# A two-convolution kernel: preparation of the second convolution moved forward, and the residual of jobs 38 to 46 added in DRAM by GpSimd DMAs

**Profiler page.** How to read it: one execution, slowest core, us unless ns; L and a number is a source line. 1 busy time by engine, 2 the same in 40 slices (tenths; PEclk the granted TensorE clock), 3 DMA queues, 4 the chain that set the end, 5 groups by cost and what they waited for, 6 DMA issues and landing times.

```text
span 484.2 us, 9355 instructions; the slowest of 8 cores (481.4 to 484.2 us)
## 1 busy us (share of the span) xinstructions
PE 424.1 (88%) x3096; PEld 402.7 (83%) x3096; DVE 402.9 (83%) x451; ACT 282.1 (58%) x498; POOL 311.9 (64%) x199
## 2 busy tenths in 40 slices
PE   0079999988988996999999997999999998878984
PEld 0069999988987996999899996999999998766773
DVE  5774479786769968999999998999999957869996
ACT  6351545768566555747765568486666453785530
POOL 9675384577567736688779776778777753813330
PEclk9999999999899998899999999899999998989998
DMA  7696969999999998999999999999979920361522
GB/s 189 153 205 157 240 182 173 206 201 204 192 222 185 214 207 198 225 188 217 217 207 222 192 218 183 189 254 188 181 138 245 193 48 3 69 198 31 173 117 114
DMA packets 124932, 86.36 MB, mean 178 GB/s; under 512 B 68452, under 2 KB 120804, under 8 KB 123732
## 3 DMA queue, kind: packets, MB, share of 16 engines
q1 hardware_dynamic: 124456, 85.74, 84.3%
q10 hardware_dynamic: 428, 0.02, 0.1%
HBM read 73.34 MB, written 12.40 MB: 177 GB/s over the span
## 4 chain that ended last, share of the span: by engine, by line
PE 35%; SPq 16%; DVE 15%; issue 14%; ACT 7%; POOL 7%; DMA 5%; DVEq 0%; ACTq 0%; POOLq 0%
PE acc L1298 35%; SPq L556 15%; DMA raw<-x 5%; DVE xt L1074 3%; DVE acc L1104 3%; POOL xt L731 2%; DVE raw L1125 2%; DVE x_lo L1084 1%; DVE yt L1115 1%; POOL xt L724 1%; DVE x_lo L1089 1%; ACT images L772 1%; POOL xt L728 1%; DVE part L1062 1%; POOL raw L741 1%
## 5 line engine op out<-in xcount | busy, mean ns | idle before, releaser
L1298 PE MATMUL acc<-x_hi,toep 128*112 128x224 f32 (+3 forms) x2064 | 413.5, 299 | 53.4 <-DVE x_lo L1084 40.4
L1298 PEld LDWEIGHTS acc<-x_hi,toep 128*112 128x112 f32 x2064 | 327.8, 186 | 70.0 <-issue 60.8
L1298 PE MATMUL acc<-x_lo,toep 128*112 128x224 f32 (+4 forms) x1032 | 309.2, 300 | 0.0
L1298 PEld LDWEIGHTS acc<-x_lo,toep 128*112 128x112 f32 x1032 | 192.4, 186 | 4.4
L798 ACT ACTIVATE x_hi<-xt 128x960 fp32r<-128x960 f32 (+1 forms) x48 | 57.7, 1203 | 71.4 <-POOL xt L729 59.3
L731 POOL TENSOR_TENSOR xt<-xt 128x960 f32<-128x960 f32 x24 | 54.4, 2266 | 59.8 <-DVE xt L1074 57.9
L724 POOL TENSOR_TENSOR xt<-xt 128x960 f32<-128x960 f32 x20 | 45.3, 2264 | 66.6 <-DVE xt L1074 66.6
L741 POOL TENSOR_TENSOR raw<-yt,raw 128x896 f32<-128x896 f32 x24 | 73.9, 3078 | 22.1 <-DVE yt L1115 21.6
L1089 DVE TENSOR_TENSOR x_lo<-xt,x_hi 128x960 fp32r<-128x960 f32 (+1 forms) x48 | 78.8, 1642 | 11.0 <-ACT x_hi L798 11.0
L772 ACT ACTIVATE images<-raw,norm 128x896 f32<-128x896 f32 x48 | 55.4, 1154 | 38.6 <-DVE xt L1074 36.4
L1104 DVE TENSOR_TENSOR acc<-acc,yt 128x896 f32<-128x896 f32 x48 | 51.8, 1079 | 19.3 <-PE acc L1298 17.6
(11 more groups left out here) (86 smaller groups left out, 198.8 us busy)
## 6 DMA issues: line engine op xcount, KB each, us to landing
toep<-padded SPq DMA_DIRECT2D x20, 460.0 KB
toep<-padded SPq DMA_DIRECT2D x24, 368.0 KB
toep<-padded SPq DMA_DIRECT2D x20, 390.0 KB
toep<-padded SPq DMA_DIRECT2D x24, 312.0 KB
out<-raw SPq DMA_DIRECT2D x5, 1344.0 KB, 6.1
toep<-padded SPq DMA_DIRECT2D x20, 310.0 KB
toep<-padded SPq DMA_DIRECT2D x24, 248.0 KB
toep<-padded SPq DMA_DIRECT2D x48, 117.0 KB
```

The lines of the kernel that those rows point to most:

```text
L1298: last = nc.tensor.matmul(dst, matrix(n, w, part), src[:, cols].rearrange("p (j b) -> p j b", b=B), start=(m == matrices[0][0] and part == ...
```

**Starting point.**

- time, median of 3 runs: 488.44 us (485.87 to 489.99)
- the profiled execution: 485.85 us, span 484.2 us on the slowest core
- spans of the 8 cores: 481.4 to 484.2 us
- busy share of the span: PE 88%, PEld 83%, DVE 83%, POOL 64%, ACT 58%
- DMA: 86.36 MB, mean 178 GB/s
- chain that ended last: PE 35%, SP's queue 16%, DVE 15%, issue 14%, ACT 7%, POOL 7%, DMA 5%

**Reference program.**

```python
# x (32, 192, 56, 56) float32; gn: group norm, 32 groups of 6 channels, no affine
x = x + conv31x31_depthwise(gn(x), weight) + bias          # padding 15
x = x + conv11x11_depthwise(gn(x), kernels)                # padding 5
# kernels: 11x11 taps per channel, made from 4 points (coord, radius, weights):
#   relu(1 - (|dy| + |dx|) / radius) for each point, weighted and summed
return x
```

**Patch.**

1. The 11x11 taps are laid out, summed and stored in jobs 0 and 1 (before: 1 to 4), both blocks of `toep2` are filled in job 2 (before: 5 and 6), and x halves 4 and 5 are loaded in jobs 2 and 3 (before: 7 and 9). `toep2` is zeroed in job 0.
2. The normalisation of group 2 (first convolution) is placed 4 jobs earlier, its statistics and those of group 3 are redistributed, and steps of normalisations are put elsewhere in the order of ACT and DVE.
3. In the tail, the rows in `raw` (input plus first convolution) of channels 14 to 22 are stored to `out` in jobs 38 to 42; for jobs 38 to 46 DVE writes the transposed image in the row order of `out`, its residual addition is gone, and GpSimd issues a DMA that adds the image to `out` in DRAM. `copy_middle` of job n+2 waits for that DMA of job n. Job 47 adds on DVE as before.

```diff
@@ -98,6 +98,16 @@
     return JOBS[n][0] == FIRST
+def accumulates(n):
+    return LAST_FIRST < n < len(JOBS) - 1
+def accumulated(n):
+    return sum(accumulates(k) and k % Y_RING == n % Y_RING for k in range(n))
 def ordinal(n):
     return JOBS[n][1] * CG + JOBS[n][2]
@@ -192,7 +202,7 @@
-NORM1_AT = {g: AT[(FIRST, g, 0)] - AHEAD - (1 if g == 1 else 2) for g in range(1, GROUPS)}
+NORM1_AT = {g: AT[(FIRST, g, 0)] - AHEAD - {1: 1, 2: 6, 3: 2}[g] for g in range(1, GROUPS)}
 NORM2_AT = {g: AT[(FIRST, g, CG - 1)] + (1 if g == 0 else 2) for g in range(GROUPS)}
 NORM_AT = {**{(FIRST, g): n for g, n in NORM1_AT.items()}, **{(SECOND, g): n for g, n in NORM2_AT.items()}}
 NORMS = [(FIRST, 0)] + sorted(NORM_AT, key=lambda x: NORM_AT[x])
@@ -203,7 +213,7 @@
 SPREAD = NORMS[1:]
-MEASURED_AHEAD = {1: (2, 2, 2, 1, 1, 1), 2: (4, 4, 3, 2, 1, 1), 3: (10, 8, 6, 4, 2, 1)}
+MEASURED_AHEAD = {1: (2, 2, 2, 1, 1, 1), 2: (4, 4, 3, 3, 2, 1), 3: (10, 6, 6, 4, 2, 1)}
 MEASURED_AT = {}
 for g, n in NORM1_AT.items():
     for c in range(CG):
@@ -213,7 +223,11 @@
 STORED_AT = {}
 for h in range(2, X_HALVES):
     STORED_AT.setdefault(AT[(SECOND, h // 2, CH * (h % 2) + CH - 1)] + 2, []).append(h)
-LOADED_AT = {1: [2], 2: [3], 7: [4], 9: [5]}
+LOADED_AT = {1: [2], 2: [3, 4], 3: [5]}
+STORED_AT = {n: [h for h in hs if 3 * h + CH - 1 < EARLY_SECONDS] for n, hs in STORED_AT.items()}
+RAW_STORED_AT = {}
+for k in range(EARLY_SECONDS - EARLY_SECONDS % CH, C - 1):
+    RAW_STORED_AT.setdefault(max(LAST_FIRST + 1 + (k - EARLY_SECONDS) // 2, AT[(SECOND, k // CG, k % CG)] + 2 if k < EARLY_SECONDS else 0), []).append(k)
 LAST = GROUPS - 1
 assert X_RING == 2 * LAST
 CHANNEL_STORED_AT = {AT[(SECOND, 0, c)] + 2: c for c in range(CG)}
...
@@ -628,22 +645,20 @@
                                 load_second(sp, N_EARLY + b, BAND_ORDER)
                     elif next_in_block(k) is not None:
                         load_second(sp, next_in_block(k), BAND_ORDER)
-                if n == 4:
+                if n == 1:
+                    sp.wait_ge(padded1_stored, 16 * 9)
+                for h in LOADED_AT.get(n, []):
+                    if h == X_RING - 2:
+                        sp.wait_ge(padded2_stored, 16 * 2)
+                        sp.wait_ge(toep2_zeroed, 1)
+                        for k in range(T_RING):
+                            load_second(sp, k, BAND_ORDER)
+                    load_x(h)
+                if n == 1:
                     sp.wait_ge(w2_lo_ready, 2)
                     for e, size in enumerate((f2.plane, size2)):
                         sp.dma_start(padded2[:, e * f2.plane:e * f2.plane + size], padded2_tile[QUARTER * e:QUARTER * e + C, 0:size]
                                      ).then_inc(padded2_stored, 16)
-                if n == 5:
-                    sp.wait_ge(padded2_stored, 16 * 2)
-                    sp.wait_ge(toep2_zeroed, 1)
-                    load_second(sp, 0, BAND_ORDER)
-                if n == 6:
-                    load_second(sp, 1, BAND_ORDER)
-                if n == 1:
-                    sp.wait_ge(padded1_stored, 16 * 9)
-                for h in LOADED_AT.get(n, []):
-                    load_x(h)
                 if n in CHANNEL_LOADED_AT:
                     c = CHANNEL_LOADED_AT[n]
                     h, at = 2 * LAST + c // CH, c % CH
@@ -655,20 +670,27 @@
                     sp.wait_ge(residual_added, AT[(SECOND, 0, c)] + 1)
                     sp.dma_start(dram_half(out, h, at, at + 1), raw_half(h, at, at + 1)).then_inc(out0_stored[c], 16)
                 for h in STORED_AT.get(n, []):
-                    if h < X_HALVES - 1:
-                        sp.wait_ge(residual_added, AT[(SECOND, h // 2, CH * (h % 2) + CH - 1)] + 1)
-                        store(h)
-            for h in range(X_HALVES):
-                if AT[(SECOND, h // 2, CH * (h % 2) + CH - 1)] + 2 >= len(JOBS):
-                    for c in range(CH):
-                        sp.wait_ge(residual_added, AT[(SECOND, h // 2, CH * (h % 2) + c)] + 1)
-                        store(h, c, c + 1)
+                    sp.wait_ge(residual_added, AT[(SECOND, h // 2, CH * (h % 2) + CH - 1)] + 1)
+                    store(h)
+                for k in RAW_STORED_AT.get(n, []):
+                    conv = SECOND if k < EARLY_SECONDS else FIRST
+                    sp.wait_ge(residual_added, AT[(conv, k // CG, k % CG)] + 1)
+                    h, at = k // CH, k % CH
+                    sp.dma_start(dram_half(out, h, at, at + 1), raw_half(h, at, at + 1)).then_inc(raw_stored[k], 16)
+            sp.wait_ge(last_added, 1)
+            h, at = (C - 1) // CH, (C - 1) % CH
+            sp.dma_start(dram_half(out, h, at, at + 1), raw_half(h, at, at + 1)).then_inc(raw_stored[C - 1], 16)
             for c in range(CG):
                 sp.wait_ge(out0_stored[c], 16)
-            for h in range(2, X_HALVES):
-                late = AT[(SECOND, h // 2, CH * (h % 2) + CH - 1)] + 2 >= len(JOBS)
-                sp.wait_ge(out_stored[h], 16 * (CH if late else 1))
+            for hs in STORED_AT.values():
+                for h in hs:
+                    sp.wait_ge(out_stored[h], 16)
+            for k in [k for ks in RAW_STORED_AT.values() for k in ks] + [C - 1]:
+                sp.wait_ge(raw_stored[k], 16)
+            for r in range(Y_RING):
+                sp.wait_ge(y_added[r], 16 * accumulated(len(JOBS) + (r - len(JOBS)) % Y_RING))
         @block.gpsimd
         def _(pool):
@@ -741,19 +763,33 @@
                 nc.gpsimd.tensor_tensor(rows, y_tile(n).rearrange("p (j h e) -> p h j e", h=HB, e=2), rows, ALU.add
                                         ).then_inc(residual_added, 1)
+            def accumulate(n):
+                k = ordinal(n)
+                h, at = k // CH, k % CH
+                pool.wait_ge(image_ready, n + 1)
+                pool.wait_ge(raw_stored[k], 16)
+                nc.gpsimd.dma_start(dram_half(out, h, at, at + 1), y_tile(n).rearrange("p (c n) -> p c n", c=1),
+                                    accum_op=ALU.add).then_inc(y_added[n % Y_RING], 16)
             for n in range(len(JOBS)):
+                def clear(b):
+                    pool.wait_ge(conv_done, FIRST_JOBS[-2] + 1)
+                    nc.gpsimd.memset(toep1[:, 0, b * f2.block:(b + 1) * f2.block].bitcast(F32), 0.0).then_inc(idle_cleared, 1)
+                if n == LAST_FIRST:
+                    clear(0)
                 for k in transposed_during(n):
                     differences(k)
-                if n == LAST_FIRST:
-                    pool.wait_ge(conv_done, FIRST_JOBS[-2] + 1)
-                    for b in range(LATE_BLOCKS):
-                        nc.gpsimd.memset(toep1[:, 0, b * f2.block:(b + 1) * f2.block].bitcast(F32), 0.0).then_inc(idle_cleared, 1)
+                if n == 0:
+                    nc.gpsimd.memset(toep2[:].bitcast(F32), 0.0).then_inc(toep2_zeroed, 1)
+                    pool.wait_ge(toep2_zeroed, 1)
                 if not adds_on_vector(n):
                     add_residual(n)
-                if n == 1:
-                    nc.gpsimd.memset(toep2[:].bitcast(F32), 0.0).then_inc(toep2_zeroed, 1)
-                    pool.wait_ge(toep2_zeroed, 1)
+                if accumulates(n):
+                    accumulate(n)
+                if n == LAST_FIRST:
+                    clear(1)
         @block.scalar
         def _(act):
@@ -800,7 +836,10 @@
             def copy_middle(n):
                 conv, g, c = JOBS[n]
                 act.wait_ge(middle_done, n + 1)
-                if n >= Y_RING:
+                if n >= Y_RING and accumulates(n - Y_RING):
+                    act.wait_ge(y_added[n % Y_RING], 16 * accumulated(n))
+                elif n >= Y_RING:
                     act.wait_ge(residual_added, n - Y_RING + 1)
                 bank = banks(n)[0]
@@ -941,15 +980,18 @@
             for n in range(len(JOBS)):
                 spread = NORMS_AT[n]
-                if not copied_ahead(n):
+                if not copied_ahead(n) and n != LAST_FIRST + 2:
                     copy_middle(n)
                 if n + AHEAD in JUST_NORMED:
                     normalise(n + AHEAD)
                 for x in spread:
-                    if x[0] == FIRST:
+                    if x[0] == FIRST and waits_for_own(n):
                         gather(*x)
                 if n + AHEAD + 1 not in JUST_NORMED:
                     normalise(n + AHEAD + 1)
+                if n == 0:
+                    lay_taps2()
+                    high_taps2()
                 if copied_ahead(n + 1):
                     copy_middle(n + 1)
                 if waits_for_own(n):
@@ -964,8 +1006,12 @@
                 else:
                     high_inner(n + AHEAD)
                     for x in spread:
+                        if x[0] == FIRST:
+                            gather(*x)
                         deviation(*x)
                     high_outer(n + AHEAD)
+                    if n == LAST_FIRST + 1:
```

(43 more changed lines are left out.)

**Forecast.** Full DMA engines and a nearly full TensorE were to bound the head from 82 us, VectorE's beat the tail. 488.4 - 2 (head) - 3 (beat) - 1 (jobs 38, 39) + 1 (stalls) gave about 483; predicted 482.5 us, range 474 to 495.

**Effect.** Change in run time: +2.1%.

The changed kernel takes 498.17 us (median of 4 runs, 497.61 to 498.72); beside it the kernel before takes 488.02 us (485.87 to 489.99). The ratio is 1.0208, 95% interval 1.0169 to 1.0247: slower by 10 us, and above the forecast range of 474 to 495 us. The ratios here leave out executions that took over 1.5% longer than the kernel's fastest, or in which one die's cores ran longer at a lower clock.

What follows compares the result with a forecast made beforehand.

Steps and rivals of the forecast that it cites:

- 11.3 against 11.6 us: Tail: image ready, GpSimd issue 1.5 us, landing 6.8, copy and output sums 3 make 11.3 us; two beats give 11.6.
- a slower outcome: Whole kernel: slower by over 1%, chance 0.23; strongest way there: addition's DMA beside raw stores and tap loads, about 499 us.
- four pairs of jobs of 16.5 us each: Tail, slower case: addition takes 12 us instead of 6.8, each job pair 16.5 instead of 12.4; four pairs cost 16 us.
- the stores' 6.8 us: Tail: the addition's DMA lands in 6.8 us, as the stores take.
- 1 us for all partial stalls: Tail: 1 us taken off the gain, since the addition's DMA leaves nearly no room.
- the beat: Tail: VectorE's 6.21 us per job falls to about 5.8, as TensorE needs 5.79; 0.4 x 8 = 3 us gained.
- the gain at jobs 38 and 39: Tail: another 1 us gained where the residual addition stands between other steps.
- a gain of 2 us: Head: net gain 2 us, bound 6, from x landing early for group 2 and smaller TensorE gaps.
- The 5 us: Head: tap blocks of jobs 4 and 5 come some 5 us late behind the moved loads, given back later.

**Why the prediction was wrong.**

Forecast were 482.5 us, a gain of 1%; measured were 498.17 us, ratio 1.0208 (1.0169 to 1.0247). A job is one convolution of one channel; up to job 37 is called the head here, jobs 38 to 47 the tail. A raw row is a channel's input plus first convolution, to which the new DMA adds the second convolution's image in DRAM.

**The main cause** is the start of the tail. The raw rows of channels 12 to 22 were stored in jobs 37 to 42, just when the first images were to be added to them in DRAM. GpSimd stood 6.9 us at the first addition until its raw row had landed, with the next job's differences behind it. Then the first three additions took 10.45, 10.46 and 10.69 us on full DMA engines (share 1.10 at 440 to 460 us), and ScalarE, which needs the buffer (`yt`) that an addition reads from, waited up to 4.0 us a time. Jobs 39 to 40 took 15.06 us instead of 8.63, mean over the cores. With eight of these raw rows stored in job 36 instead, and one more in job 35, the kernel took 489.30 us: 8.9 of the 10.2 us were back. In that kernel the first addition was issued 5.8 us sooner after job 37 and landed 2.3 us faster, mean over the cores, so the wait for the raw row was the larger part. With the tail alone the kernel was slower by 1.72% (1.0172, 1.0127 to 1.0217), with the head alone by 0.66% (1.0066, 1.0040 to 1.0092).

**Right: where room was tight.** The prediction said that the addition's DMA was off the path only with nearly nothing to spare (11.3 against 11.6 us), and gave a slower outcome a chance of 0.23, with 499 us as its time. That the time came near is luck, for the way was another: not four pairs of jobs of 16.5 us each, but one step, at the first additions.

**Wrong: the terms of the addition.** It took the stores' 6.8 us for the landing and 1 us for all partial stalls. The median landing on the slowest core was 5.8 us, well under that; the first three took 10.5 to 10.7 us. And it had no term at all for the wait of the addition for its own raw row, though that wait stands in the diff, nor for what GpSimd, working in order, holds up meanwhile. That wait cannot be left out: the Trainium skill says (DMA: Bandwidth & Descriptors, "Rules for kernel authors") that another write of the same bytes that lands while an accumulating DMA is under way is lost, and to wait for the earlier DMA's semaphore. No run here tried it without.

**Wrong: the load on the DMA engines.** The tail's traffic was counted in landing times, not in engine time. Each of the nine additions of an image fills all 16 engines for 3.2 us, where a plain store of it by GpSimd takes 1.1 us; with raw stores and tap loads beside them the share rose from 0.43 to 1.10 at 440 to 460 us. In one run with the additions replaced by plain stores the tail took 65.10 us, mean over cores, instead of 69.49, and 63.83 before the change.

**Mis-sized: the beat.** VectorE lost its residual addition, as forecast, and was no longer what set the beat; but the beat fell from 6.21 to 6.00 us, not to 5.8. TensorE was not the next limit. A loop of four steps was: VectorE transposes the image in (1.17 us), GpSimd takes differences (2.27), ScalarE makes the high part (1.01), VectorE the low part (1.16), and only then comes the next transposition. With the short waits between them that is 6.0 us, and VectorE's idle 0.68 us before the low part is its sign. The loop is read from the trace; no run shortened one of its steps. So the 3 us forecast from the beat were 1.6: jobs 40 to 47 took 39.14 us instead of 40.72 in the kernel with the early stores.

**Wrong: the gain at jobs 38 and 39.** Another 1 us was forecast there. Jobs 37 to 39 did gain 1.6 us (12.84 instead of 14.48), but job 40 gave it back even with the early stores: 23.1 us from job 37 to 40 in both kernels, mean over the cores. Before job 40 ScalarE works through the last group's statistics and normalisation, which the change does not shorten. What is left as the tail's gain without the stall is the 1.6 us of the beat.

**Wrong: the head.** Forecast was a gain of 2 us, with tap blocks some 5 us late and this given back. Measured: job 8 was 12.4 us late, mean over cores, 4.2 us were left at job 37, and the head alone cost 0.66%. Two steps failed. The 5 us do not follow from the prediction's own figures: 18 us of transfer put into a stretch with 6.6 us free leave 11.4 us, and the head alone was 12.0 us late. With the two halves of x alone put there job 8 was 7.7 us late, with the two blocks of second-convolution taps (`toep2`) alone not at all. And only part is given back. The direction was right for the two halves of x: with the early fill of the blocks undone and the halves left early, job 14 ended at 211.4 us, within what the old head shows (211.1 and 213.1 us in two kernels), since the halves no longer stood among the loads of jobs 8 to 14 (53.0 us for these jobs instead of 60.4), and the kernel took 485.35 us, ratio 0.9952 (0.9925 to 0.9979), 0.5% faster than before. The fill of the blocks, 0.72 MB, is what was never given back: 4.3 us at job 8, the same at jobs 14 and 37. It made the first of the two halves land 4.7 us later, right ahead of the taps that TensorE then waited for. With the blocks filled in jobs 5 and 6 again, TensorE was busy for 29.4 of the 30 us at 110 to 140 us, where they are loaded, so they held up next to nothing there. From job 14 to 37 every head takes 203 to 204 us, so next to nothing is regained there.

No run joins the two repairs, the raw rows stored in job 36 and the blocks filled in jobs 5 and 6.

**What to carry to other kernels.**

A DMA that adds in DRAM brings two deadlines, its target landed before it starts and its source buffer held until it ends: do the stores that it builds on while the DMA engines have room (here in job 36 instead of jobs 38 to 41, where their busy share in the kernel before was 0.41 at 385 to 400 us and 0.08 at 400 to 420; worth 8.9 us), and count its engine time as three stores. When an engine that sets a beat is relieved, look for the next limit among loops that pass through several engines, not only at the next busiest one. Before loads are moved forward, compare their transfer time with the free share of that stretch: what does not fit comes off the loads behind it. Then ask where they stood before: loads that held up nothing there, like these blocks, bring nothing by going earlier.

**What the runs showed of the hardware.**

- An addition in DRAM of a 128 x 3,584 byte image keeps the 16 DMA engines busy 3.2 us, a plain store of it by the same queue 1.1 us. It went in 144 packets, the plain store in about 80. Median landing: 5.8 us against 2.8 us. With the engines full it was 10.5 us against 7.9 us for the first of them.
- GpSimd's issue of such a DMA takes 0.87 to 1.18 us of its timeline with the addition, 0.54 to 0.77 us without.
- On busy DMA engines SyncE's issue time did not go by the bytes of a DMA: eight tap loads of 29 to 117 KB took 9.42 us, the eight of 92 to 460 KB right behind them 15.28 us, a half of x of 1,344 KB 0.57 to 1.20 us. The packets of the small ones are mostly under 512 bytes. The Trainium skill names 512 bytes as the least transfer for line rate (DMA: Bandwidth & Descriptors, "Specifications"). The runs do not settle whether that counted here: at 55 to 82 us the head with these blocks put first moved 6.2 MB, mean over cores, the head without them 6.4 MB, and the cores of one run lie between 5.9 and 6.6 MB.
- TensorE's clock fell with its waits: the mean granted clock was 0.81 and 0.83 at 82 to 100 and 100 to 120 us of the changed kernel, where TensorE idled 5.5 and 4.5 us, and 0.74 at 440 to 460 us, where it idled 6.8 us, so part of each stretch ran at 1.2 GHz instead of 2.4. A matmul of 128x448 took 450 ns at 440 to 460 us, on average, against 380 ns in the kernel before at a granted clock of 1.00. A new wait of TensorE can cost more than its own length.
